# First cross attention: packed transposes, values by DMA, four heads' exponentials on ScalarE, attended rows copied by VectorE

### What is the reference?

```python
def _L0_xattn_ref(values, keys, queries, mask, Wv, Wk, Wq, Wo, bo):
    N, q_len = (queries.shape[0], queries.shape[1])          # 64, 128
    v = values.reshape(N, v_len, HEADS, HEAD_DIM)            # 77 positions, 16 heads of 8
    k = keys.reshape(N, k_len, HEADS, HEAD_DIM)
    q = queries.reshape(N, q_len, HEADS, HEAD_DIM)
    v = jnp.einsum('nlhd,ed->nlhe', v, Wv)
    k = jnp.einsum('nlhd,ed->nlhe', k, Wk)
    q = jnp.einsum('nlhd,ed->nlhe', q, Wq)
    energy = jnp.einsum('nqhd,nkhd->nhqk', q, k)
    energy = jnp.where(mask == 0, jnp.float32(-1e+20), energy)
    attention = jax.nn.softmax(energy / np.sqrt(EMBED), axis=3)
    out = jnp.einsum('nhql,nlhd->nqhd', attention, v).reshape(N, q_len, EMBED)
    return out @ Wo.T + bo
...
x = _layernorm(x + _L0_attn_ref(x, ...))
x = _layernorm(x + _L0_xattn_ref(ctx_1024, ctx_1024, x, mask, ...))
x = _layernorm(x + _L0_ffn_ref(x, ...))
...
```

### Which lines change?

The 16 heads' probabilities of a row (16 x 77 = 1232) lie in one buffer of 10 x 128 columns, and TensorE transposes ten blocks of 128 columns instead of sixteen of 77. The values come by one DMA a batch from an array that the host lays out to fit these blocks (zeros where a block holds another group's heads), with four buffers; the attended rows are 13 products instead of 16. The probabilities of heads 12 to 15 are exponentiated by ScalarE straight from the PSUM bank, with the negated maximum as bias and the sum as a second result; VectorE's subtraction and sums cover heads 0 to 11. VectorE copies the attended rows that ScalarE copied before. The output product and the residual of a batch are done one step later, ahead of the transposes and of the maxima. The softmax scale is put into the key weights, the three weights come block-diagonal from the host, and the context is no longer held in SBUF as a whole.

```diff
+def attended():
+
+
+    last = lambda t: -(-308 * (t + 1) // 128)
+    chunks = [list(range(308 * t // 128, last(t))) for t in range(4)]
+    return [(c[i], t, i == 0, i == len(c) - 1) for i in range(max(map(len, chunks))) for t, c in enumerate(chunks) if i < len(c)]
+
...
 def phase_b(nc, st, dram):
     N = B
-    plan = Steps(N, 4, 4, 8, unroll=4)
+    plan = Steps(N, 4, 5, 8, unroll=4)
+    PB, HK = 10, H * SC
+    TG = ((0, 4), (4, 8), (8, 10))
+    VH = 12
+    PIECES = attended()
...
-        p = f.sb("p", [S, 4, H, SC])
+        p = f.sb("p", [S, 4, PB * 128])
+        vb = f.sb("vb", [128, 4, len(PIECES) * 32])
+        pT = f.sb("pT", [128, 2, PB, S])
...
+                done(sp, o_ps, n - 4, 4)
+                src = dram["ctxb"][bass.ds(n * 128, 128), :] if not isinstance(n, int) else dram["ctxb"][128 * n:128 * n + 128, :]
+                sp.dma_start(vb[:, s, :], src).then_inc(vb_in[s], 16)
...
-                nc.gpsimd.tensor_tensor(p[:, s], p[:, s], rc[:, s % 2].unsqueeze(2).to_broadcast([S, H, SC]),
+                ph = p[:, s, 0:HK].rearrange("p (h k) -> p h k", k=SC)
+                nc.gpsimd.tensor_tensor(ph, ph, rc[:, s % 2].unsqueeze(2).to_broadcast([S, H, SC]),
-                src = st.CTX[:, n, :].rearrange("p (g j d) -> p j g d", j=4, d=HD)
-                nc.gpsimd.tensor_copy(dst[:, :, :, 0:HD], src).then_inc(v_sb, 1)
 
             def step(n, s):
                 if plan.has(n - 2):
                     normalize(n - 2, (s - 2) % 4)
-                if plan.has(n - 3):
-                    values(n - 3, (s - 3) % 4)
...
                 done(pe, sub_sb, n - 1)
                 for r in range(4):
+                    if r == 3:
+                        done(pe, e3_sb, n - 1)
...
-            def turn_p(n, s, j):
-                if j == 0:
+            def turn_p(n, s, c):
+                if c == 0:
                     done(pe, pn_sb, n)
-                if not isinstance(n, int) or 4 * n + j >= 2:
-                    pe.wait_ge(t_sb, n * 4 + (j - 1))
-                for g in range(4):
-                    last = nc.tensor.transpose(ps_t[:, j % 2, S * g:S * g + S], p[:, s, 4 * g + j, :], st.ident[:])
+                if not isinstance(n, int) or 3 * n + c >= 2:
+                    pe.wait_ge(t_sb, n * 3 + (c - 1))
+                a, b = TG[c]
+                for j in range(a, b):
+                    last = nc.tensor.transpose(ps_t[:, (3 * s + c) % 2, S * (j - a):S * (j - a) + S], p[:, s, 128 * j:128 * j + 128],
+                                               st.ident[:])
                 last.then_inc(t_ps, 1)
 
             def attend(n, s):
-                done(pe, v_sb, n)
+                pe.wait_ge(vb_in[s], 4 * n + (16 - 4 * s))
                 done(pe, r_sb, n - 1)
-                pe.wait_ge(t_sb, n * 4 + 4)
-                for j in range(4):
-                    for g in range(4):
-                        last = nc.tensor.matmul(ps_o[32 * g:32 * g + 32, 0:S], vpad[:, s % 2, 128 * j + 32 * g:128 * j + 32 * g + 32],
-                                                pT[:, s % 2, j, g, :], start=j == 0, stop=j == 3)
-                last.then_inc(o_ps, 1)
+                pe.wait_ge(t_sb, n * 3 + 3)
+                for i, (c, t, first, final) in enumerate(PIECES):
+                    last = nc.tensor.matmul(ps_o[32 * t:32 * t + 32, 0:S], vb[:, s, 32 * i:32 * i + 32], pT[:, s % 2, c, :],
+                                            start=first, stop=final)
+                    if final:
+                        last.then_inc(o_ps, 1)
 
             def output(n, s):
                 done(pe, oT_sb, n)
-                nc.tensor.matmul(ps_o[:, 256:256 + D], oT[:, s % 2, :], wvo[:], start=True, stop=True).then_inc(y_ps, 1)
+                nc.tensor.matmul(ps_o[:, 384:384 + D], oT[:, s % 2, :], wvo[:], start=True, stop=True).then_inc(y_ps, 1)
 
             def step(n, s):
                 if plan.has(n):
                     scores(n, s)
+                if plan.has(n - 5):
+                    output(n - 5, (s - 5) % 4)
                 if plan.has(n - 3):
                     turn_p(n - 3, (s - 3) % 4, 0)
                     turn_p(n - 3, (s - 3) % 4, 1)
...
                     turn(n + 3, (s + 3) % 4)
                 if plan.has(n - 3):
                     turn_p(n - 3, (s - 3) % 4, 2)
-                if plan.has(n - 4):
-                    output(n - 4, s)
-                if plan.has(n - 3):
-                    turn_p(n - 3, (s - 3) % 4, 3)
             plan.run(pe, step)
...
-            nc.scalar.activation(gt[:], ps_x[:, 0:D], ACT.Copy).then_inc(w_sb, 1)
+            nc.scalar.activation(gt[:], ps_x[:, 0:D], ACT.Copy, scale=scale).then_inc(w_sb, 1)
...
             def exps(n, s):
                 done(act, sub_sb, n)
-                flat = p[:, s].rearrange("p h k -> p (h k)")
-                nc.scalar.activation(flat, flat, ACT.Exp, scale=scale).then_inc(p_sb, 1)
...
+                flat = p[:, s, 0:VH * SC]
+                nc.scalar.activation(flat, flat, ACT.Exp).then_inc(p_sb, 1)
+
+            def exps_bank(n, s):
+                done(act, mx_sb, n)
+                done(act, rc_sb, n - 2)
+                done(act, t_ps, n - 4, 3)
+                for j in range(H - VH):
+                    h = VH + j
+                    last = nc.scalar.activation(p[:, s, SC * h:SC * h + SC], ps_s[:, 3, SC * j:SC * j + SC], ACT.Exp,
+                                                bias=mx[:, s % 2, h:h + 1], accum_out=rs[:, s % 2, h:h + 1])
+                last.then_inc(e3_sb, 1)
+
+            def copy_p(n, s, c):
+                a, b = TG[c]
+                act.wait_ge(t_ps, n * 3 + (c + 1))
+                if c == 0:
+                    done(act, o_ps, n - 2, 4)
+                nc.scalar.activation(pT[:, s % 2, a:b].rearrange("p j q -> p (j q)"), ps_t[:, (3 * s + c) % 2, 0:S * (b - a)],
+                                     ACT.Copy).then_inc(t_sb, 1)
 
             def step(n, s):
-                if plan.has(n - 1):
-                    exps(n - 1, (s - 1) % 4)
+                if plan.has(n - 3):
+                    copy_p(n - 3, (s - 3) % 4, 0)
                 if plan.has(n + 2):
                     rows_in(n + 2, (s + 2) % 4)
                 if s % 2 == 1 and plan.has(n + 3):
                     copy_keys(n + 3, (s + 3) % 4)
                 if plan.has(n - 3):
-                    copy_p(n - 3, (s - 3) % 4, 0)
                     copy_p(n - 3, (s - 3) % 4, 1)
+                if plan.has(n):
+                    exps_bank(n, s)
+                    exps(n, s)
+                if plan.has(n - 3):
+                    copy_p(n - 3, (s - 3) % 4, 2)
                 if plan.has(n + 4):
                     entry(n + 4, s)
-                if plan.has(n - 4):
-                    outputs(n - 4, s)
-                if plan.has(n - 3):
-                    copy_p(n - 3, (s - 3) % 4, 2)
-                    copy_p(n - 3, (s - 3) % 4, 3)
             plan.run(act, step)
...
-            for out, w in ((bdq, st.w["b_wq"]), (bdk, st.w["b_wk"]), (bdv, st.w["b_wv"])):
-                nc.vector.tensor_tensor(out[:], w[:], st.w["bd8"][:], ALU.mult).then_inc(bd_sb, 1)
-            nc.vector.tensor_copy(identb[:], st.ident[:]).then_inc(bd_sb, 1)
+            nc.vector.tensor_copy(identb[:], st.ident[:]).then_inc(id_sb, 1)
...
-                nc.vector.tensor_reduce(rs[:, s % 2, :], p[:, s], AX.X, ALU.add).then_inc(rs_sb, 1)
+                nc.vector.tensor_reduce(rs[:, s % 2, 0:VH], p[:, s, 0:VH * SC].rearrange("p (h k) -> p h k", k=SC), AX.X,
+                                        ALU.add).then_inc(rs_sb, 1)
                 done(dve, rs_sb, n)
+                done(dve, e3_sb, n)
                 done(dve, pn_sb, n - 2)
                 nc.vector.reciprocal(rc[:, s % 2, :], rs[:, s % 2, :]).then_inc(rc_sb, 1)
 
             def centre(n, s):
                 done(dve, s_ps, n, 4)
+                done(dve, e3_sb, n - 2)
                 sc = ps_s[:, :, 0:4 * SC].rearrange("p a (h k) -> p a h k", k=SC)
-                nc.vector.tensor_reduce(mx[:, s % 2], sc, AX.X, ALU.max).then_inc(mx_sb, 1)
+                nc.vector.tensor_reduce(mx[:, s % 2], sc, AX.X, ALU.max, negate=True).then_inc(mx_sb, 1)
                 done(dve, mx_sb, n)
-                done(dve, t_ps, n - 4, 4)
-                nc.vector.tensor_tensor(p[:, s].rearrange("p (a h) k -> p a h k", a=4), sc,
-                                        mx[:, s % 2].rearrange("p (a h) -> p a h", a=4).unsqueeze(3).to_broadcast([S, 4, 4, SC]),
-                                        ALU.subtract).then_inc(sub_sb, 1)
+                done(dve, t_ps, n - 4, 3)
+                nc.vector.tensor_tensor(p[:, s, 0:VH * SC].rearrange("p (a h k) -> p a h k", a=3, k=SC), sc[:, 0:3],
+                                        mx[:, s % 2, 0:VH].rearrange("p (a h) -> p a h", a=3).unsqueeze(3).to_broadcast([S, 3, 4, SC]),
+                                        ALU.add).then_inc(sub_sb, 1)
+
```

(69 more changed lines are left out.)

### What did one profiled run look like?

How to read it: one execution, slowest core, us unless ns; L and a number is a source line. 1 busy time by engine, 2 the same in 40 slices (tenths; PEclk the granted TensorE clock), 3 DMA queues, 4 the chain that set the end, 5 groups by cost and what they waited for, 6 DMA issues and landing times. The chain is left out here.

```text
span 2177.0 us, 52954 instructions
## 1 busy us (share of the span) xinstructions
PE 1971.8 (91%) x18311; PEld 1402.0 (64%) x18311; DVE 1444.8 (66%) x3032; ACT 1142.9 (52%) x2079; POOL 773.3 (36%) x737
## 2 busy tenths in 40 slices
PE   7999689999979999999997999989999999994764
PEld 6999556667644444444445774458888888883543
DVE  5777589999944445545546964447777777774575
ACT  5777468888843333333335643345566666652233
POOL 1111256666623333333333420014444444441120
PEclk9999779999989999999999989999999999995776
DMA  4522300000014112111110007752222222221002
GB/s 170 146 39 39 81 19 8 7 9 7 3 39 159 45 78 78 42 75 78 73 45 1 0 2 299 304 189 86 85 84 84 76 82 84 84 61 50 1 9 69
DMA packets 124598, 157.09 MB, mean 72 GB/s; under 512 B 6556, under 2 KB 112284, under 8 KB 114716
## 3 DMA queue, kind: packets, MB, share of 16 engines
q1 hardware_dynamic: 123804, 155.67, 22.0%
q10 hardware_dynamic: 720, 0.46, 0.1%
HBM read 107.06 MB, written 49.05 MB: 72 GB/s over the span
## 5 line engine op out<-in xcount | busy, mean ns | idle before, releaser
L1485 POOL TENSOR_TENSOR e_pn<-e_p,e_rc 128x1232 f32<-128x1232 f32 x64 | 219.6, 3431 | 178.5 <-DVE e_rc L1718 178.5
L849 POOL TENSOR_TENSOR c_gu<-c_tb,c_sg 128x512 f32<-128x512 f32 x128 | 162.1, 1266 | 330.7 <-PE c_ps_y L894 164.1
L983 ACT ACTIVATE c_sg<-c_ps_a 128x512 f32<-128x512 f32 x160 | 95.6, 597 | 238.3 <-PE c_ps_b L879 238.1
L1570 PE MATMUL e_ps<-e_vo,EW 128*128 128x128 f32 x1280 | 175.3, 277 | 2.9 <-ACT EW L1638 2.9
L670 ACT ACTIVATE b_pT<-b_ps_t 77x512 f32<-77x512 f32 x256 | 145.0, 591 | 59.5 <-PE b_ps_t L602 54.7
L1539 PE MATMUL e_ps<-cT,e_g 128*128 (+1 forms) x1024 | 166.8, 296 | 5.2 <-ACT EW L1625 5.2
L878 PE MATMUL c_ps_a<-c_h,w_c_w 128*128 128x512 f32 x320 | 166.7, 603 | 0.0
L1638 ACT ACTIVATE EW<-e_ps 128x512 f32<-128x512 f32 (+1 forms) x192 | 99.9, 523 | 123.6 <-PE e_ps L1559 123.6
L879 PE MATMUL c_ps_b<-c_h,w_c_w 128*128 128x512 f32 x320 | 164.3, 595 | 0.0
L894 PE MATMUL c_ps_y<-c_gu,w_c_w 128*128 128x512 f32 x320 | 163.3, 592 | 0.5 <-POOL c_gu L849 0.5
L1570 PEld LDWEIGHTS e_ps<-e_vo,EW 128*128 128x128 f32 x1280 | 160.3, 193 | 3.8 <-issue 3.8
(11 more groups left out here) (383 smaller groups left out, 4347.9 us busy)
## 6 DMA issues: line engine op xcount, KB each, us to landing
e_vo<-vo_dram SPq DMA_DIRECT2D x64, 640.0 KB, 4.5
vo_dram<-e_vb SPq DMA_DIRECT2D x38, 1024.0 KB, 3.9
c_cb<-cb_dram SPq DMA_DIRECT2D x32, 1024.0 KB, 5.5
XT<-xT_dram SPq DMA_DIRECT2D x1, 3584.0 KB, 12.2
a_xa<-x_dram SPq DMA_DIRECT2D x1, 3584.0 KB, 22.0
sums_dram<-a_xa SPq DMA_DIRECT2D x14, 256.0 KB, 3.7
X<-sums_dram SPq DMA_DIRECT2D x7, 512.0 KB
CTX<-ctx_dram SPq DMA_DIRECT2D x1, 2464.0 KB
```

The lines of the kernel that those rows point to most:

```text
L849: nc.gpsimd.tensor_tensor(gu[:, i % GR, :], tb[:, i % 2, :], sg[:, q, :], ALU.mult).then_inc(gp_sb, 1)
L1485: nc.gpsimd.tensor_tensor(pn[:, s % 2, 0:SC, :], p[:, s % 2].rearrange("p h k -> p k h"), rc[:, s % 2].unsqueeze(1).to_broadcast([S, SC, H ...
L1570: last = nc.tensor.matmul(ps_y[:, 0:D], pT[:, s % 2, j, :], vo[:, s, j, :], start=j == 0, stop=j == PC - 1)
```

### What were the times without the change?

| | before |
|---|---|
| time, median of 3 runs | 2184.08 us (2181.83 to 2185.2) |
| profiled execution: time, span | 2178.81 us, 2177.0 us |
| busy over the span: TensorE, VectorE, ScalarE, GpSimd | 91%, 66%, 52%, 36% |
| `phase_b`: first operation, last operation | 263.5 us, 622.9 us |
| start of `phase_b`: fill of the buffer of transposed probabilities with zeros, GpSimd | 3.59 us |
| loads of the keys' context, 77 KB each, median to landing | 1.9 us |

### Faster or slower?

Slower: a run takes 0.6% more time than it did.

The kernel after takes 2196.57 us, median of 4 runs (2194.94 to 2198.29), against 2183.22 us before (2181.83 to 2185.2, 4 runs). The ratio is 1.006 with a 95% interval of 1.0044 to 1.0076. It is slower by 13.4 us.

The account below looks back on a forecast made before the run. The prediction took a new serial loop through VectorE and TensorE as the bound: 1.68 + 0.43 + 0.64 + 1.53 + 1.12 = 5.40 us a batch. That is 8 us more over 64 batches, less some 2.5 us: 2189 us, range 2171 to 2204.

Parts of the forecast that it names:

- the likeliest case: Whole kernel: 2189 us as the likeliest time; slower by over 0.2% was given chance 0.47.
- VectorE sets the pace before the change: First cross attention, kernel before: VectorE works almost without a gap and bounds a batch at 5.28 us.
- Sums and subtraction shrink to about 1.07 and 1.12 us, the copy adds 0.28 us: VectorE, each batch: sums 1.07 for 1.42 us, subtraction 1.12 for 1.44, added copy 0.28; work falls about 0.4 us.
- TensorE's ten transposes instead of sixteen, ScalarE's three copies instead of four, and the values' DMA do not set the pace: Other engines: their reduced work does not set the pace; the values' DMA has about four batches of lead.
- The four exponentials run beside the subtraction: ScalarE: the four exponentials start at the maxima and run alongside VectorE's subtraction.
- The new ring takes 5.40 us: Serial loop of subtraction, scores, output product, residual and maxima: 5.40 us a batch, 0.12 us more than before.
- A batch took 5.28 us before the change, so each loses 0.12 us: First cross attention: 280 / 53 = 5.28 us a batch before, 0.12 us more after, over 64 batches.
- The start gives back about 2.5 us, since the fill of the transposed buffer goes: Start of the stage: the 3.59 us fill of the transposed buffer goes, an estimated gain of some 2.5 us.
- 8 us more less 2.5 us, 2189 us: Total: 8 us more over 64 batches, some 2.5 us back at the start, likeliest time 2189 us.
- If the output product comes in time and VectorE stays busy, 4.85 us a batch and near 2155 us: Strongest opposite case: about 4.85 us a batch, kernel near 2155 us; faster by over 0.2% had chance 0.31.

### Why was the prediction right in its direction and too small in its size?

The prediction gave a loss of some 5 us as the likeliest case, 2189 us, and the loss was 13.4 us. The main cause of it is the order of the work, not any of the new operations. The change does the output product of a batch on TensorE directly behind the scores of a later batch, and puts the residual that needs it ahead of the maxima on VectorE. VectorE takes its operations in the order in which they are written, so the maxima wait for an output product that they do not need, the next scores wait for the subtraction behind the maxima, and the whole becomes a serial ring of 5.58 us a step. This is shown twice: with only the output product moved ahead of the scores the kernel took 2159.38 us instead of 2196.57; with only this order put into the kernel before, it took 2219.6 us instead of 2184.03. The order costs some 36 us, and the rest of the change gains some 23 us (with the output product moved ahead, 2159.38 us against 2182.12 for the kernel before beside it); the loss is what is left. That the residual behind the maxima, in place of the output product ahead of the scores, would open the ring as well was not tried.

The Trainium skill, "PSUM — Partial Sum Buffer", "Engine vs sequencer instructions", says that the queues of ScalarE, VectorE and GpSimd are strict FIFO. The trace agrees: at 407.69 us VectorE was free, the scores complete at 407.68, and the maxima started at 408.92, behind the residual and the statistics.

Point by point:

- *VectorE sets the pace before the change.* Right. It was busy for 93% of the time from 300 to 560 us.
- *Sums and subtraction shrink to about 1.07 and 1.12 us, the copy adds 0.28 us.* Measured 1.10, 1.12 and 0.28 us. This relief is real but was hidden behind the new wait: VectorE's share fell to 81%, with 0.69 us idle a step before the residual. Where the wait was removed, by the output product moved ahead of the scores, the four heads on ScalarE were worth 34 to 36 us (2195.73 us without them, 2159.38 with them). The copy was free in the ring: given back to ScalarE, with the order kept, it left the time at 2197.93 us. In the same order, with all 16 heads on VectorE, the kernel took 11.7 us more than the kernel before (2195.73 and 2184.03), about the copy's 0.20 us a step; that it is the copy was not isolated.
- *TensorE's ten transposes instead of sixteen, ScalarE's three copies instead of four, and the values' DMA do not set the pace.* Right as far as the traces tell. TensorE waited for the subtraction 1.1 to 1.4 us a step. The values' load took 2.4 us to land, median, and no product waited for it; of the keys' context three loads early in the stage were waited for, 3.4 us in all.
- *The four exponentials run beside the subtraction.* Right: they were out 0.11 us behind the end of the subtraction (406.21 and 406.10 us), in the next step 0.27 us, each time ahead of the last mask. With all 16 heads given back to VectorE, in the same order, the kernel took 2223.64 us, and its undisturbed steps were longer by the 0.32 us of subtraction that the move to ScalarE had taken out of the ring; some more of its time is a lower granted clock, 0.96 for 1.00.
- *The new ring takes 5.40 us: from the end of the subtraction to the end of the scores 1.68, to the residual 0.43, to the maxima 0.64, to the subtraction 1.53, and its own length 1.12.* The mechanism was right, the sum 0.20 us short. Measured in one step of the kernel after it is 1.70 + 0.57 + 0.65 + 1.56 + 1.12 = 5.60 us (the subtraction before it ends at 411.60 us):

```profile
412.50 0.80 PE L604 MATMUL b_ps_s<-b_kbd,b_xT 32*128 32x308 f32 x8
...
413.87 0.29 DVE L752 TENSOR_TENSOR X<-b_ps_o,X 128x128 f32 x1 [0.68 <-PE b_ps_o L631]
...
414.52 1.42 DVE L737 TENSOR_REDUCE b_mx<-b_ps_s 128x16 f32<-128x1232 f32 x1
...
416.08 1.12 DVE L740 TENSOR_TENSOR b_p<-b_ps_s,b_mx 128x924 f32<-128x924 f32 x1
```

  The term that was mis-sized most is the second, from the end of the scores to the residual: 0.43 us was put together with a row from the last steps of the stage, which are written out one by one, and it is 0.57 us inside the loop, where nearly all steps are. In written-out steps of the kernel after the same stretch is again 0.46 us, and most whole steps are 5.13 to 5.16 us.
- *A batch took 5.28 us before the change, so each loses 0.12 us.* The number before was taken from a count of 53 in 280 us; from maxima to maxima it is 5.255 us inside the loop. So the loss per step in the loop was 0.32 us and not 0.12 us. The error of the sum, 0.20 us, is larger than the 0.12 us on which the direction rested. It lay on the side of the loss; as large on the other side, the same sum would have named the wrong direction. To that extent the direction was luck.
- *The start gives back about 2.5 us, since the fill of the transposed buffer goes.* Measured 2.4 us. That the end of the stage gives back 1.8 us was not foreseen.
- *8 us more less 2.5 us, 2189 us.* The steps cost 17.4 us more, start and end gave 4.2 us back, and the time was 2196.57 us, in the range of 2171 to 2204 us but 7.6 us above the likeliest case.
- *If the output product comes in time and VectorE stays busy, 4.85 us a batch and near 2155 us.* This did not happen, as the product was issued behind the scores. With it ahead of them it did: 4.93 us a step and 2159.38 us. The prediction's own terms, 0.35 and 0.32 us saved and 0.28 us added, give 5.28 less 0.39, 4.89 us, and not 4.85.

The Trainium skill, "Perfetto Trace Analysis", "Identifying the Most-Contended Engine", advises to improve the engine with the highest occupancy. By that rule alone the change would have gained, since VectorE lost 0.36 us of work a step (0.32 + 0.32 less 0.28). Measured, its share fell from 93% to 81% and the time rose by 13.4 us; the gain from the lighter VectorE came only when the output product was moved ahead of the scores, at 2159.38 us. The Trainium skill, "Perfetto Trace Analysis", "Optimization Strategy", has the reader look for the gaps on that engine and for what ends them. The trace agrees with that: the gap before the residual, 30.5 us from 300 to 560 us, named the cause.

### What carries over to other kernels?

When work is taken off the engine that sets the pace and pipeline steps are moved in the same change, write down the ring of waits through every engine once more, in the order of the queues: whatever stands ahead of the critical operation on its engine adds its own wait to it. A short product that only a side branch needs belongs ahead of the long ones, where its operand is ready, if its consumer stands ahead of the critical operation; here that place alone was worth 36 to 37 us. For the terms of such a ring take rows from the steps that run most often, inside the loop, and not from the first or last ones.

### What did the runs show of the hardware?

- The same step is slower inside the loop than written out, at a granted clock of 1.00 in both: 5.575 us for 5.13 us in the kernel after, 5.255 for 4.92 us in the kernel before. In the kernel after, all of it lies between operations: from the end of the subtraction to the masks 0.25 for 0.14 us in three of the loop's four steps, from the end of the output product to the residual 0.15 for 0.03 us, from the residual to the maxima 0.65 for 0.53 us, from maxima to subtraction 1.56 for 1.46 us. These are steps whose addresses come from the loop's counter; that this is the reason was not tried.
- An exponential of 77 columns with its sum is two instructions on ScalarE, 0.33 us and 0.20 us, that overlap: four pairs start 0.30 to 0.32 us apart and take 1.34 us in all (404.87 to 406.21 us), against 0.97 us for one exponential of 924 columns.
- TensorE's granted clock can fall inside a stage. In the kernel after with all 16 heads given back to VectorE, TensorE was busy for 201.25 of the 260 us from 300 to 560 us and the mean granted clock was 0.96; in the kernel after it was busy for 205.71 us at 1.00. The fall comes in short stretches. From 455 to 460 us TensorE was busy for 3.40 of 5 us at 1.00; from 460 to 465 us the mean was 0.66, between the two levels of 1.2 and 2.4 GHz; from 465 us on it was 1.00 again. What set it off was not tried.
